# A graph layer written out and pipelined over engines, and ScalarE's coefficients in another order

### Which function is being tuned?

```python
def graph(f, A):                       # f = layernorm(x), (16, 512, 128); A (512, 512)
    deg = A.sum(0) + A.sum(1) - diag(A)
    L = diag(deg) - A
    _, U = eigh(d_inv_sqrt[:, None] * L * d_inv_sqrt[None, :])
    agg = einsum('mn,bnd->bmd', U.T, f)
    out = relu(agg @ W1 + b1) @ W2 + b2
    return einsum('nm,bmd->bnd', U, out)
x = x + graph(layernorm(x), adj)
x = x + experts(layernorm(x))          # top-1 of 8 experts, hidden 512
```

### Which lines change?

The graph layer's loop is written out, with two or three buffers of each kind; TensorE works on batch t (pagg), t - 1 (ph) and t - 2 (po) in turn, and VectorE normalises batch t + 1 and adds the bias of batch t - 3 in between. In the last loop the batches are outside and the blocks inside. In the tridiagonalisation ScalarE computes es first, then copies pcol, then computes c0 and sa; c1 and the copy of the previous vector into V come after sa.

```diff
@@ tridiagonalise, ScalarE, column k @@
                     copy(zr[0:32 * W, 0, 0:n], zrow[len(parts) - 1][0:32 * W, 0:n]).then_inc(S["zrow_copied"], 1)
-                    if W <= 2:
-                        act.wait_ge(S["pcol_ready"], k + 1)
-                        copy(C[:, 0, w0:NC, 0], pcol[:, w0:NC]).then_inc(S["pcol_copied"], 1)
+                act.wait_ge(S["scalars_ready"], k + 1)
+                o.plain(line(es, half_ident[:, p:p + 1], ACT.Identity, scale=G.s_b[:, k:k + 1]))
+                if n and W <= 2:
+                    act.wait_ge(S["pcol_ready"], k + 1)
+                    copy(C[:, 0, w0:NC, 0], pcol[:, w0:NC]).then_inc(S["pcol_copied"], 1)
+                o.plain(line(c0, G.tau_b[:, k:k + 1], ACT.Identity, scale=0.5))
+                o.settle()
+                act.wait_ge(S["a_col_ready"], k + 1)
+                line(sa[:, 1:2], a_col[:, w0:w0 + 1], ACT.Identity, scale=es).then_inc(S["a_pivot_in"], 1)
+                o.plain(line(c1, G.tau_b[:, k:k + 1], ACT.Identity, scale=G.s_b[:, k:k + 1]))
                 if k:
                     v_stored(k - 1)
-                act.wait_ge(S["scalars_ready"], k + 1)
-                o.plain(line(c0, G.tau_b[:, k:k + 1], ACT.Identity, scale=0.5))
-                o.plain(line(es, half_ident[:, p:p + 1], ACT.Identity, scale=G.s_b[:, k:k + 1]))
-                o.plain(line(c1, G.tau_b[:, k:k + 1], ACT.Identity, scale=G.s_b[:, k:k + 1]))
-                act.wait_ge(S["a_col_ready"], k + 1)
                 o.settle()
-                line(sa[:, 1:2], a_col[:, w0:w0 + 1], ACT.Identity, scale=es).then_inc(S["a_pivot_in"], 1)
@@ graph_layer, TensorE @@
-            with pe.Fori(0, B) as t:
-                pe.wait_ge(f_s, t + 1)
...
+            for t in range(B + 2):
+                if t < B:
+                    pe.wait_ge(f_s, t + 1)
+                    at_least(pe, a_s, t - 1)
+                    for c in range(NC):
+                        last = nc.tensor.matmul(pagg[:, t % 2, :], f[:, t % 3, c, :], G.U[:, c, :],
+                                                start=(c == 0), stop=(c == NC - 1))
+                    last.then_inc(agg_s, 1)
+                if 0 <= t - 1 < B:
+                    u = t - 1
+                    pe.wait_ge(a_s, u + 1)
+                    at_least(pe, hr_s, u - 1)
+                    nc.tensor.matmul(ph[:, u % 2, :], G.gW1[:], aT[:, u % 2, :], start=True, stop=True).then_inc(h_s, 1)
+                if t >= 2:
+                    u = t - 2
+                    pe.wait_ge(hr_s, u + 1)
+                    at_least(pe, of_s, u - 1)
+                    for g in range(NC):
+                        last = nc.tensor.matmul(po[:, u % 2, g, :], hT[:, u % 2, g * P:(g + 1) * P], G.gW2[:],
+                                                start=True, stop=True)
+                    last.then_inc(o_s, 1)
@@ graph_layer, VectorE @@
+            centre, variance, scale = layernorm(0)
+            centre()
+            variance()
+            for t in range(B):
+                scale()
                 dve.sem_inc(f_s, 1)
+                if t + 1 < B:
+                    at_least(dve, agg_s, t - 1)
+                    centre, variance, scale = layernorm(t + 1)
+                    centre()
+                    variance()
+                if t >= 3:
+                    bias_added(t - 3)
+            for u in range(B - 3, B):
+                bias_added(u)
```

More of the change, by code:

```diff
@@ L1382, in graph_layer @@
         v, X = nc.vector, G.X
-        f = M.sb("f", [P, NC, D])
+        f = M.sb("f", [P, 3, NC, D])
         sq = M.sb("sq", [P, NC, D])
         st = M.sb("st", [P, 5, NC])
-        aT = M.sb("aT", [P, N])
-        hT = M.sb("hT", [P, N])
+        aT = M.sb("aT", [P, 2, N])
+        hT = M.sb("hT", [P, 2, N])
         O = M.sb("O", [P, NC, B, D])
-        pagg, ph, po = M.ps("pagg", [P, N]), M.ps("ph", [P, N]), M.ps("po", [P, NC, D])
+        pagg, ph, po = M.ps("pagg", [P, 2, N]), M.ps("ph", [P, 2, N]), M.ps("po", [P, 2, NC, D])
         py = M.ps("py", [P, 2, N])
@@ L1396, in graph_layer, with at_least @@
         GB = N // D
+        def at_least(engine, sem, count):
+            if count > 0:
+                engine.wait_ge(sem, count)
         @block.tensor
         def _(pe):
-            with pe.Fori(0, B) as t:
-                pe.wait_ge(f_s, t + 1)
-                for c in range(NC):
[L1403 to L1414, removed]
+            for t in range(B + 2):
[19 more added lines that the diff above has]
+                    last.then_inc(o_s, 1)
+            i = 0
+            for q in range(B // GB):
+                pe.wait_ge(of_s, (q + 1) * GB)
+                for c in range(NC):
                     if i >= 2:
@@ L1425, in _ @@
         def _(act):
[L1426 to L1432, removed]
+            act.wait_ge(root_in, 1)
+            nc.scalar.activation(st[:, 2, :], st[:, 1, :], ACT.Sqrt).then_inc(rooted, 1)
+            for t in range(B + 1):
+                if t + 1 < B:
+                    act.wait_ge(root_in, t + 2)
+                    nc.scalar.activation(st[:, 2, :], st[:, 1, :], ACT.Sqrt).then_inc(rooted, 1)
+                if t < B:
+                    act.wait_ge(agg_s, t + 1)
+                    at_least(act, h_s, t - 1)
+                    nc.scalar.copy(aT[:, t % 2, :], pagg[:, t % 2, :]).then_inc(a_s, 1)
+                if t >= 1:
+                    u = t - 1
+                    act.wait_ge(h_s, u + 1)
+                    at_least(act, o_s, u - 1)
+                    nc.scalar.activation(hT[:, u % 2, :], ph[:, u % 2, :], ACT.Relu, bias=G.gb1[:]).then_inc(hr_s, 1)
         @block.vector
@@ L1437, in _, with layernorm, bias_added @@
             dve.wait_ge(G.w_loaded, 16 * G.n_loads)
[L1438 to L1443, removed]
-                dve.sem_inc(f_s, 1)
[L1445 to L1448, removed]
+            o = Order(dve, order_s)
+            def layernorm(t):
+                return normalise_stages(nc, o, lambda: dve.wait_ge(rooted, t + 1), lambda: dve.sem_inc(root_in, 1),
+                                        X[:, :, t, :], f[:, t % 3], sq[:], st, NC)
+            def bias_added(u):
+                dve.wait_ge(o_s, u + 1)
+                v.tensor_tensor(O[:, :, u, :], po[:, u % 2], G.gb2[:].unsqueeze(1).broadcast_to([P, NC, D]),
+                                ALU.add).then_inc(of_s, 1)
+            centre, variance, scale = layernorm(0)
[3 more added lines that the diff above has]
+                scale()
+                dve.sem_inc(f_s, 1)
+                if t + 1 < B:
+                    at_least(dve, agg_s, t - 1)
[6 more added lines that the diff above has]
+                bias_added(u)
             i = 0
-            for c in range(NC):
-                for q in range(B // GB):
+            for q in range(B // GB):
+                for c in range(NC):
                     dve.wait_ge(y_s, i + 1)
```

### Where does the old version spend its time?

One profiled execution on the slowest core, in us unless ns is written; L12 is line 12 of the kernel. 1 busy time (PEld: TensorE's weight loads), 2 busy tenths in 40 slices (PEclk: granted clock), 3 DMA queues, 4 the chain that ended last, 5 costly groups with the idle time before them and its releaser, 6 DMA issues. The chain is left out here.

```text
span 5606.4 us, 77880 instructions
## 1 busy us (share of the span) xinstructions
PE 3828.7 (68%) x20140; PEld 1854.1 (33%) x20140; DVE 3820.5 (68%) x17681; ACT 2109.2 (38%) x8031; POOL 1435.0 (26%) x4913
## 2 busy tenths in 40 slices
PE   7889888888888888888889242232100054699999
PEld 4445444444433333333333110010000032244444
DVE  7787777877766666666665888888888733244444
ACT  3455545554444444444443556666200000012111
POOL 0777777777777730000000000000000000000000
PEclk9999999999988888776675676666555576799999
DMA  0000000000000000000000000000000100000000
GB/s 9 2 2 1 2 1 1 1 1 1 1 1 1 1 1 1 1 1 1 1 1 1 0 0 0 0 0 0 0 0 0 49 0 0 0 4 6 7 6 8
DMA packets 17622, 16.28 MB, mean 3 GB/s; under 512 B 1880, under 2 KB 14560, under 8 KB 17248
## 3 DMA queue, kind: packets, MB, share of 16 engines
q1 hardware_dynamic: 17248, 12.02, 0.8%
HBM read 7.83 MB, written 4.19 MB: 2 GB/s over the span
## 5 line engine op out<-in xcount | busy, mean ns | idle before, releaser
L282 PE MATMUL h_trailing<-h_zeros 128*128 128x512 bf16 x4118 | 1325.6, 441 | 0.0
L282 PEld LDWEIGHTS h_trailing<-h_zeros 128*128 128x128 bf16 x4118 | 467.3, 136 | 233.9 <-issue 86.2
L327 PE MATMUL h_prow<-A,h_vp 128*32 128x256 f32 (+1 forms) x4336 | 487.1, 396 | 65.9 <-DVE h_vp L566 54.3
L839 PE MATMUL ev_pairs<-ev_sgn,ev_ident_bf 128*128 128x480 bf16 x256 | 125.2, 489 | 539.5 <-ACT ev_sgn L806 539.5
L1529 PE MATMUL ffn_pE<-fWd,ffn_hT 128*128 128x512 f32 x1024 | 479.2, 629 | 0.0
L350 PE MATMUL h_dve_bank<-h_sel,h_rows 128*128 128x1 f32 x2552 | 399.8, 254 | 4.7 <-ACT h_rows L402 4.6
L365 ACT ACTIVATE t_b<-h_dve_bank,h_sc 128x1 f32<-128x1 f32 x511 | 133.5, 261 | 687.1 <-DVE h_sc L564 687.1
L689 POOL TENSOR_TENSOR leaf_qi<-leaf_q,leaf_minus 1x2 f32<-1x2 f32 x540 | 375.8, 696 | 42.3
L350 PEld LDWEIGHTS h_dve_bank<-h_sel,h_rows 128*128 128x128 f32 x2552 | 365.9, 201 | 23.4 <-issue 10.0
L872 DVE SCALAR_TENSOR_TENSOR ev_H<-ev_H,ev_ne2s,ev_t 128x120 f32<-128x120 f32 x992 | 340.9, 344 | 35.4
L402 ACT COPY h_rows<-h_prow 128x256 f32<-128x256 f32 (+3 forms) x766 | 252.1, 329 | 253.2 <-PE h_prow L327 248.8
(11 more groups left out here) (493 smaller groups left out, 7611.1 us busy)
## 6 DMA issues: line engine op xcount, KB each, us to landing
out_y<-X SPq DMA_DIRECT2D x16, 256.0 KB, 2.3
fWd<-in_L_ffn_Wd SPq DMA_DIRECT2D x8, 256.0 KB
A<-in_adj SPq DMA_DIRECT2D x1, 1024.0 KB, 5.3
fW<-in_L_ffn_W SPq DMA_DIRECT2D x1, 256.0 KB
gW<-in_L_gnn_W SPq DMA_DIRECT2D x2, 64.0 KB
X<-in_x SPq DMA_DIRECT2D x4, 0.5 KB, 9.6
gb<-in_L_gnn_b SPq DMA_DIRECT2D x1, 64.0 KB
gb<-in_L_gnn_b SPq DMA_DIRECT2D x1, 0.5 KB
```

The costliest lines, as they stand in the source:

```text
L282: nc.tensor.matmul(spare[:, 0:n], zeros[:, 0:P], zeros[:, 0:n], start=True, stop=True)
L327: last = mm(prow[32 * i:32 * i + 32, part, lo:hi], x[:, w0 + i, :], A[:, w0 + i, lo:hi], start=True, stop=True)
```

### How long did it take before?

| what | value |
|---|---|
| time, median of 3 runs | 5592.15 us (5562.67 to 5597.13) |
| profiled execution, its own time | 5608.14 us |
| its span | 5606.4 us |
| TensorE / VectorE / ScalarE / GpSimd busy | 68% / 68% / 38% / 26% |
| graph layer, first batch's start to the last bias | 4592.66 to 4863.88 us |
| graph layer, last loop | to 4919.93 us |
| granted clock, 50 to 760 and 760 to 1500 us | 0.96, 0.95 |
| granted clock in 100 us stretches, 1500 to 2200 us | 0.80 to 0.90 |
| granted clock in 100 us stretches, 2200 to 3100 us | 0.64 to 0.80 |
| granted clock, 4600 to 4875 us | 0.72 |

### Did it help?

New time over old: 0.9392, so faster.

The changed kernel takes 5236.98 us (median of 4 runs, 5227.15 to 5266.85) against 5583.27 us before, a ratio of 0.9392 with a 95% interval of 0.9341 to 0.9442: 346 us less. The profiled execution took 5227.15 us, its span is 5225.4 us, its mean granted clock 0.857 where it was 0.797.

What follows compares the result with a forecast made beforehand. Both stages were taken as bound by a chain through several engines, the pipelined graph layer by its busiest engine. 5592 - 155 - 50 - 35 = 5352 us; predicted 5350 us, range 5245 to 5420 us.

Steps and rivals of the forecast that it cites:

- The graph layer: Graph layer, pipelined: about 6 us a batch with TensorE at the high clock, 116 us in place of 271, 155 us less.
- The wait for sa: Tridiagonalisation, at most two blocks left: es first starts a_pivot about 0.26 us sooner, leaving 64 us to gain, 50 taken.
- the discount for the low clock: Tridiagonalisation: where TensorE runs at the low clock its filler matmuls gate the sums, so 50 us taken, not 64.
- The clock of the narrow columns: Tridiagonalisation, narrow columns: shorter idle stretches should lift the granted clock, 0.64 to 0.90 there; 35 us added.
- Wide columns stay as they are: Tridiagonalisation, columns with more than two blocks left: no change in time.
- The other side: All narrow columns at the low clock, 6.9 us each: 1775 us instead of 1603, ending at about 5610 us.

### Why was the prediction wrong, though its mechanisms were right?

**The graph layer.** The forecast was that TensorE, once it hardly idles, gets the high clock, and that a batch then takes about 6 us, with 20 us of filling, draining and warming up: 116 us for 271. That held. In the trace of the changed kernel a batch takes 5.78 us on average, bound by VectorE; the clock of the stretch rose from 0.72 to 0.95, and eight passes over 512 columns took 3.70 us instead of 6.44 us. The rest of the 101 us is 101 - 16 x 5.78 = 8.6 us and not 20. The gain was forecast as 155 us; with the graph layer changed alone the kernel took 5411.05 us and not 5582 us, 171 us less. The "TensorE: Matmul & The Clock Gate" page of the Trainium skill, in its part on the HAM clock gate, says that TensorE's default state is the throttled one and that activity releases it. The trace agrees: pagg ran at 6.44 us when TensorE had idled 6.88 us ahead of it, and at 3.70 us with 0.42 us of idle time a batch.

**The wait for sa.** sa is the last coefficient that ScalarE makes for a column, and VectorE needs it for the input of the sum of the dots. The forecast was that sa starts 0.26 us sooner in narrow columns, those with at most two blocks left, and that of 103 us of waits 64 us could go, of which 50 us were taken because fillers at the low clock would hide the rest. (With 0.15 us of each wait staying, 248 waits leave 66 us; 64 us is 248 x 0.26.) VectorE's waits for sa fell from 103.2 to 55.8 us, by 47 us. Narrow columns at the high clock in both kernels, compared at the same place, were 0.16 us shorter with two blocks left and 0.23 us with one; 124 x 0.16 + 124 x 0.23 makes 48 us.

That 48 us is so near 50 us is partly luck: two things that cancel were not in the forecast. The change also swapped two waits ahead of sa, which cost 0.06 us a column, 15 us in 248 of them; in the one run with these two waits alone swapped back, VectorE's waits for sa were 37.7 us, 65 us less than before. And the discount for the low clock was hardly needed, since only 13 narrow columns stayed long. Its reason is seen in few columns. In the kernel before, the sum of the dots started 0.12 us after its input in most of the long columns, and at the high clock 0.11 us after it. In the changed kernel, with its shorter chain, the fillers do hold the sum up in the four long columns with one block left, where it starts 0.41 us after its input:

```profile
2578.64 1.87 PE L282 MATMUL h_trailing<-h_zeros 128*128 128x512 bf16 x4
...
2579.67 0.22 DVE L556 SCALAR_TENSOR_TENSOR h_mvd<-h_ya,ident,h_sa 128x2 f32<-128x2 f32 x1 [0.22 <-ACT h_sa L419]
...
2580.30 0.43 PE L355 MATMUL h_dve_bank<-h_mvd,ones 128*128 128x3 f32 x2
```

In both kernels the fillers behind the sum hold up the next product with x in a long column with one block left, by 0.5 us.

**The clock of the narrow columns: the step that failed.** The forecast added 35 us for a higher granted clock there. It was worth about 146 us. The main cause of the unexpected part of the gain is that 0.16 to 0.23 us less idle time of TensorE, in a column of 5.1 to 5.6 us, let it keep the high clock: ahead of the sum of the dots it idled 0.63 us before, and about 0.46 us (two blocks) and 0.40 us (one block) in the changed kernel, in the median of the short columns. The narrow columns come in two kinds, short ones with a median of 5.1 to 5.6 us, at the high clock, and long ones with a median of 6.8 to 6.9 us. With the graph layer changed and the old order of ScalarE's coefficients 115 of 248 were long, with the new order 13. Of the columns with two blocks left 45 fewer were long, at 6.83 - 5.56 = 1.27 us each, and of those with one block 57 fewer, at 6.88 - 5.31 = 1.57 us each: 57 + 89 = 146 us. With the 48 us above that is 194 us, where the stage itself lost 190 us (1574.2 to 1384.2 us). The range was missed by only 8 us, and the graph layer's extra 16 us and a time before of 5583 us in place of 5592 us helped to miss it; but of the terms of the sum only this one was far off, by 111 us.

Two runs show that the clock is a cause of its own, and that TensorE's activity moves it. The kernel before with nothing but one more matmul on zeros in each narrow column, which closed TensorE's gap ahead of the sum of the dots from 0.63 to 0.41 us, took 5441 us instead of 5582 us, with VectorE waiting for sa as long as ever (103.1 us). The changed kernel with one such matmul taken away kept its short waits (56.0 us) and took 5443 us instead of 5237 us. The experiments do not tell apart whether the gap itself or something else that a filler changes with it decides; that stays open.

The trace of the kernel before had what was needed to size this. 143 of the 248 narrow columns counted were of the long kind; 67 of them cost 1.26 us each and 76 some 1.61 us, which makes about 207 us at stake. And in the wide columns, where TensorE idled less at that place (0.34 us in the column at 703 us, under 0.3 us in the median of the short ones), the clock was 0.96. A term that can be anything between 0 and 207 us was given as 35 us, and the range below the forecast was too short for it.

**"Wide columns stay as they are."** They did not quite. The changed kernel starts sa 0.06 us later after the reduction there, which the swap of two waits explains: the wait for the reduction now stands behind the wait for ScalarE's own coefficients. Most wide columns got 0.05 us longer, and all 254 together took 12 us more than in the kernel with the graph layer changed alone. With the two waits swapped back, short columns are 0.06 us shorter and the one run took 5178 us.

**The other side.** The forecast named one way to be wrong: all narrow columns fall to the low clock, and the kernel ends at 5610 us. It shows that the clock was seen as the largest unknown; the runs showed it in the other direction. With one filler less in the changed kernel the idle time ahead of the sum was 0.2 us longer, 125 narrow columns were long again and 206 us were lost.

### What carries over to other kernels?

When the same step of a loop has two lengths in the trace, count both kinds and price the whole difference first. Here a change that moved TensorE's idle time by 3 to 4% of the step was worth 146 us by the clock and 48 us by the wait that it removed, and one filler less turned the clock's part back. One matmul on zeros more in the gap tests this in one edit. When two waits stand ahead of one critical instruction, try both orders.

### What did the runs show of the hardware that was not expected?

- The granted clock of a stretch turned over a difference of about 0.2 us of idle time in a column of 5.1 to 5.6 us: 0.84 and 0.71 (two blocks and one) with 0.63 us ahead of the sum in the kernel before, 0.99 and 0.95 with 0.41 us once a filler was added, 0.97 with 0.40 to 0.46 us in the changed kernel, 0.73 and 0.79 with 0.64 to 0.70 us once one of its fillers was taken. Each gap is the median of the short columns. It takes no long pause: in none of the narrow columns of the kernel before did TensorE idle over 0.92 us in one piece.
- At the low clock the fillers themselves are on the path, in this long column of the kernel before:

```profile
2603.22 1.87 PE L282 MATMUL h_trailing<-h_zeros 128*128 128x512 bf16 x4
...
2604.54 0.22 DVE L555 SCALAR_TENSOR_TENSOR h_mvd<-h_ya,ident,h_sa 128x2 f32<-128x2 f32 x1 [0.46 <-ACT h_sa L422]
...
2604.88 0.57 PE L355 MATMUL h_dve_bank<-h_mvd,ones 128*128 128x3 f32 x2
2605.32 1.44 PE L282 MATMUL h_trailing<-h_zeros 128*128 128x512 bf16 x3
...
2606.69 0.64 PE L327 MATMUL h_prow<-A,h_vp 128*32 128x128 f32 x2
```

  The four fillers last until the sum of the dots, which they hardly delay here: it starts 0.12 us after its input. But the three behind it take 1.44 us instead of 0.81 us, and the next product with x starts 0.58 us after x was complete (2606.11). At the high clock TensorE idled there and waited for x (0.16 us at 2014.72 in the changed kernel, where the product starts 0.06 us after x).
- The order of two semaphore waits ahead of one ScalarE instruction was worth 0.06 us in the median short column, wide or narrow (one run).
